# mLSTM attention and mixture of experts: scores over one head's 32 rows in four row blocks

### Which function is being tuned?

```python
def _mlstm_head(q, k, v, ig, fg):            # one head: q, k, v are 512 x 32
    log_fg = jax.nn.log_sigmoid(fg)
    cs = jnp.concatenate([jnp.zeros((1, 1), q.dtype), jnp.cumsum(log_fg, axis=0)], axis=0)
    fg_mat_full = cs - cs.T
    log_fg_matrix = jnp.where(ltr, fg_mat_full[1:, 1:], -jnp.inf)      # ltr: lower triangle
    log_D = log_fg_matrix + ig.T
    max_log_D = jnp.max(log_D, axis=-1, keepdims=True)
    D = jnp.exp(log_D - max_log_D)
    C = (q @ (k.T / jnp.sqrt(DH))) * D
    normalizer = jnp.maximum(jnp.abs(C.sum(-1, keepdims=True)), jnp.exp(-max_log_D))
    return C / (normalizer + EPS) @ v
# x + rms-normed heads of layernorm(x) against ctx; then layernorm and
# 32 experts, one a token, at most 80 tokens each (silu(x Wg) * (x Wu)) Wd, added to x
```

### What was edited?

The scores of each head contract over that head's 32 rows alone, straight from `qT` and `kT`. Head `g * 4 + t` uses row block `t` and writes to bank `t`, columns `g * 128` on; one chunk's scores so take half of each of four banks, in place of two whole banks, and wait for the multiply of the chunk before. `qm`, its memset and its 64 copies are gone. The order of the heads in `decay` is now `t, g`; `store_m` writes `mrows` in that order, with two DMAs for a sequence in place of one.

```diff
-            def spread_queries(n):
-                ...
-                for h in range(HG):
-                    r = slice(h * HD, (h + 1) * HD)
-                    sp.dma_start(qm[r, n % 2, :, h, :], qT[r, :, chunk(n)]).then_inc(qm_in[n % 2], 16)
-
-            spread_queries(0)
-            spread_queries(1)
 ...
             def store_m(f):
                 sp.wait_ge(m_ready, f + 1)
                 for b in range(f * HB, (f + 1) * HB):
                     r = b % HB * NH
-                    sp.dma_start(mrows[b].rearrange("c (h i) -> h c i", h=NH),
-                                 neg_row[r:r + NH, :].rearrange("h (c i) -> h c i", c=CH)).then_inc(m_in[b], 16)
+                    for g in range(G):
+                        sp.dma_start(mrows[b].rearrange("c (t g i) -> g t c i", g=G, i=P)[g],
+                                     neg_row[r + g * HG:r + (g + 1) * HG, :].rearrange("h (c i) -> h c i", c=CH)
+                                     ).then_inc(m_in[b], 16)
 ...
             for n in range(2, NT):
-                spread_queries(n)
 ...
-            nc.gpsimd.memset(qm[:], 0.0).then_inc(zeros_set, 1)
 ...
             def scores(n):
-                pe.wait_ge(qm_in[n % 2], 16 * HG * (n // 2 + 1))
-                if n >= 2:
-                    pe.wait_ge(c_ready, n - 1)
+                if n == 0:
+                    pe.wait_ge(qk_copied, NT)
+                else:
+                    pe.wait_ge(c_ready, n)
                 for g in range(G):
-                    last = nc.tensor.matmul(pq[:, 2 * (n % 2) + g, :], kT[:, g, chunk(n)],
-                                            qm[:, n % 2, g].rearrange("p h i -> p (h i)"), start=True, stop=True)
+                    for t in range(HG):
+                        r = slice(t * HD, (t + 1) * HD)
+                        last = nc.tensor.matmul(pq[:, t, g * P:(g + 1) * P], kT[r, g, chunk(n)], qT[r, g, chunk(n)],
+                                                start=True, stop=True)
                 last.then_inc(scores_done, 1)
 ...
             def decay_scores(n):
-                V.scalar_tensor_tensor(out=decay[:, n % 5, :],
-                                       in0=pq[:, 2 * (n % 2):2 * (n % 2) + 2, :].rearrange("p g i -> p (g i)"),
-                                       scalar=float(HD) ** -0.5, in1=decay[:, n % 5, :],
+                v = decay[:, n % 5, :].rearrange("p (t x) -> p t x", t=HG)
+                V.scalar_tensor_tensor(out=v, in0=pq[:, :, 0:G * P], scalar=float(HD) ** -0.5, in1=v,
                                        op0=ALU.mult, op1=ALU.mult).then_inc(c_ready, 1)
```

More of the change, by code:

```diff
@@ L96, in build @@
         sq = sb("sq", [P, 2, NH, HD])
-        qm = sb("qm", [P, 2, G, HG, P])
         xt = sb("xt", [P, 2, D])
@@ L221, in build @@
         zeros_set, wg_ready = sem("zeros_set"), sem("wg_ready")
-        qm_in = [sem(f"qm_in{i}") for i in range(2)]
         coef_ready = sem("coef_ready")
@@ L285, in store_base @@
                 sp.dma_start(out_t[:, n, :], base[:, n % 2, :]).then_inc(base_out[n % 2], 16)
-            def spread_queries(n):
-                if n == 0:
-                    sp.wait_ge(zeros_set, 2)
-                sp.wait_ge(qk_copied, n + 1)
-                if n >= 2:
-                    sp.wait_ge(scores_done, n - 1)
-                for h in range(HG):
-                    r = slice(h * HD, (h + 1) * HD)
-                    sp.dma_start(qm[r, n % 2, :, h, :], qT[r, :, chunk(n)]).then_inc(qm_in[n % 2], 16)
-            spread_queries(0)
-            spread_queries(1)
             def store_m(f):
@@ L305, in store_m @@
                     r = b % HB * NH
-                    sp.dma_start(mrows[b].rearrange("c (h i) -> h c i", h=NH),
-                                 neg_row[r:r + NH, :].rearrange("h (c i) -> h c i", c=CH)).then_inc(m_in[b], 16)
+                    for g in range(G):
+                        sp.dma_start(mrows[b].rearrange("c (t g i) -> g t c i", g=G, i=P)[g],
+                                     neg_row[r + g * HG:r + (g + 1) * HG, :].rearrange("h (c i) -> h c i", c=CH)
+                                     ).then_inc(m_in[b], 16)
             def load_m(n):
                 b, c = divmod(n, CH)
-                sp.wait_ge(m_in[b], 16)
+                sp.wait_ge(m_in[b], 16 * G)
                 if n == 4:
@@ L396, in _ @@
             pool.wait_ge(ones_set, 1)
-            pool.wait_ge(zeros_set, 2)
+            pool.wait_ge(zeros_set, 1)
             mask_m(0)
@@ L521, in decay_of @@
                 for h in range(NH):
-                    v = decay[:, n % 5, h * P:(h + 1) * P]
+                    k = h % HG * G + h // HG
+                    v = decay[:, n % 5, k * P:(k + 1) * P]
                     last = nc.scalar.activation(v, v, ACT.Exp,
@@ L723, in outputs @@
                 for h in range(NH):
-                    last = nc.tensor.matmul(pown[:, h * H1:h * H1 + CW], decay[:, n % 5, h * P:(h + 1) * P],
+                    k = h % HG * G + h // HG
+                    last = nc.tensor.matmul(pown[:, h * H1:h * H1 + CW], decay[:, n % 5, k * P:(k + 1) * P],
                                             ve[:, n % 4, h * H1:h * H1 + CW], start=True, stop=True)
@@ L948, in running_max @@
                     for b in range(HB):
-                        dve.wait_ge(m_in[b], 16)
+                        dve.wait_ge(m_in[b], 16 * G)
                 V.tensor_scalar(neg_row[0:R, :], m_row[0:R, :], -1.0, None, ALU.mult).then_inc(m_ready, 1)
```

### What does the profiler show before the change?

The page is one execution under the profiler, slowest core; times in us unless marked ns, Lnnn a source line. Parts: engine busy times, 40 slices in busy tenths (PEclk is TensorE's granted clock), DMA queues, the critical chain, the costliest instruction groups (busy, mean ns, idle before and its releaser), DMA issues.

```text
span 273.6 us, 5033 instructions
## 1 busy us (share of the span) xinstructions
PE 228.9 (84%) x1588; PEld 193.9 (71%) x1588; DVE 174.4 (64%) x497; ACT 105.6 (39%) x285; POOL 125.0 (46%) x129
## 2 busy tenths in 40 slices
PE   0899786646996996998894759899999999999990
PEld 1899754533884765676573659899999999999980
DVE  3683836799899899999989640354454454454430
ACT  1246479946376685679433350000100100100100
POOL 6230033232364463524788173245645655655642
PEclk9999999996899799799898559999999999999998
DMA  7950089799879775141821053775969796990000
GB/s 211 351 165 2 5 292 336 232 310 242 284 229 305 238 245 184 36 123 58 290 99 40 0 172 115 155 232 162 323 232 329 239 369 222 375 358 21 22 26 17
DMA packets 37722, 52.30 MB, mean 191 GB/s; under 512 B 6435, under 2 KB 22314, under 8 KB 37696
## 3 DMA queue, kind: packets, MB, share of 16 engines
q1 hardware_dynamic: 35392, 47.86, 55.6%
q0 software_dynamic: 2304, 4.12, 4.4%
HBM read 40.92 MB, written 9.58 MB: 185 GB/s over the span
## 4 chain that ended last, share of the span: by engine, by line
PE 54%; DVE 24%; ACT 7%; issue 6%; DMA 3%; POOL 3%; SPq 1%; POOLq 1%; DVEq 0%; ACTq 0%
PE pq L842 22%; PE pq L850 10%; PE pq L694 3%; PE pown L638 3%; POOL small L417 3%; ACT decay L523 3%; PE pstate L859 2%; DVE rowsX L1119 2%; DVE hs L1115 2%; DVE st L1123 2%; PE pq L679 2%; DMA rowsX<-in_x_dram 2%; DVE small L1061 1%; DMA decay<-mrows 1%; PE pown L725 1%
## 5 line engine op out<-in xcount | busy, mean ns | idle before, releaser
L842 PE MATMUL pq<-qkT,W 128*128 128x96 f32 x512 | 65.9, 282 | 0.0
L842 PEld LDWEIGHTS pq<-qkT,W 128*128 128x128 f32 x512 | 64.2, 199 | 0.1
L456 POOL DMA_INDIRECT out_dram<-qkT x32 | 29.2, 912 | 43.9 <-DVE qkT L1267 43.6
L625 ACT ACTIVATE qkT<-pq 128x160 f32<-128x160 f32 x32 | 9.7, 303 | 91.0 <-PE pq L842 91.0
L523 ACT ACTIVATE decay<-decay,tok 128x128 f32<-128x128 f32 x128 | 39.0, 388 | 1.0 <-POOL decay L393 1.0
L1258 DVE TENSOR_TENSOR qkT<-pq,qkT 128x160 f32<-128x160 f32 x32 | 10.4, 324 | 45.0 <-ACT qkT L625 45.0
L694 PE MATMUL pq<-qm,qkT 128*128 128x512 f32 x64 | 35.8, 687 | 0.0
L393 POOL TENSOR_SCALAR_AFFINE_SELECT decay<-decay 128x1024 f32<-128x1024 f32 x16 | 17.5, 1092 | 38.5 <-DMA decay<-mrows 38.5
L850 PE MATMUL pq<-W,qkT 128*80 128x256 f32 x128 | 32.8, 380 | 0.0
L417 POOL TENSOR_TENSOR small<-small,cst 128x16 f32<-128x16 f32 (+1 forms) x9 | 23.9, 2662 | 19.1 <-DVE small L1064 19.1
L725 PE MATMUL pown<-ve,decay 128*128 128x96 f32 x256 | 30.9, 274 | 1.2 <-ACT ve L511 1.2
(11 more groups left out here) (147 smaller groups left out, 372.0 us busy)
## 6 DMA issues: line engine op xcount, KB each, us to landing
decay<-mrows SPq DMA_DIRECT2D x16, 512.0 KB, 5.2
W<-in_L_ffn_w_gate_dram SPq DMA_DIRECT2D x32, 256.0 KB, 4.0
W<-in_L_ffn_w_up_dram SPq DMA_DIRECT2D x32, 256.0 KB, 4.2
W<-in_L_ffn_w_down_dram SPq DMA_DIRECT2D x32, 256.0 KB, 4.9
xbuf<-xinit SPq DMA_DIRECT2D x1, 2600.0 KB, 13.7
qkT<-xbuf SPq DMA_DIRECT2D x7, 325.0 KB, 3.7
qm<-qkT SPq DMA_DIRECT2D x64, 32.0 KB, 2.7
out_dram<-base SPq DMA_DIRECT2D x16, 128.0 KB, 2.1
```

Source lines behind the costliest of these rows:

```text
L456: nc.gpsimd.indirect_dma_start(out=out_rows, out_offset=bass.IndirectOffsetOnAxis(ap=erow[0:C, d % NR, D + 3:D + 4].bitcast(U32), axis=0), ...
L842: last = nc.tensor.matmul(o_, w, extT[:, e % 2, g, :], start=(g == 0), stop=(g == G - 1))
```

### How long did it take before?

| what | value |
|---|---|
| median of three runs | 275.86 us (274.14 to 277.78) |
| the profiled execution | 275.44 us, span 273.6 us |
| PE, PEld busy | 228.9 us (84%), 193.9 us (71%) |
| DVE busy | 174.4 us (64%) |
| ACT, POOL busy | 105.6 us (39%), 125.0 us (46%) |
| L694 PE MATMUL `pq<-qm,qkT` x64 | 35.8 us, mean 687 ns |
| DMA issues `qm<-qkT` | x64, 32 KB each, 2.7 us to landing |

### What happened to the run time?

Change in run time: +0.91%.

| | before | after |
|---|---|---|
| median | 275.83 us (20 runs, 272.64 to 278.67) | 279.5 us (20 runs, 275.48 to 284.91) |
| ratio | | 1.0091, 95% interval 1.0057 to 1.0125 |
| profiled execution, span | 275.44 us, 273.6 us | 276.92 us, 275.0 us |
| granted clock over the span | 0.933 | 0.895 |
| PE busy | 228.9 us | 219.4 us |

The kernel became slower by 0.9%, clear of its interval; 273.5 us had been forecast. The ratio leaves out runs more than 1.5% above the fastest of their kernel, of which the changed one has many; the medians of all runs differ by 1.3%.

A forecast was written before the change was run, and what follows sets the result against it. VectorE was taken as nearest to a bound, idle 4.8 us of 75 in the loop. 275.9 us, less 3.0 for shorter scores, plus 0.6 for stores, gave 273.5 us, between 269.5 and 277.

The forecast's parts named there:

- 1.15 us a chunk: TensorE's scores in each of 16 chunks: from 1.88 us to 0.73 us, 18 us of TensorE in all.
- the granted clock of 0.87 to 0.91 in the loop: TensorE's clock in the four stretches from 65 to 140 us, noted beside VectorE's idle time; no term used it.
- the 18 us forecast: TensorE time to be removed from the scores over 16 chunks, at 1.15 us a chunk.
- The row blocks do overlap: Scores, read from the warm-up ahead of the experts: sixteen records of 32 rows by 128 columns take 0.73 us together.
- The one way to a slower kernel that it named: Scores exposed after each multiply, VectorE waiting 0.73 us in 15 chunks: about 284.5 us; slower had chance 0.08.
- the single buffer: Scores wait for the previous chunk's multiply; VectorE's state, combine and norm work outlasts 0.73 us, so mostly nothing is exposed.
- The stores of the row maxima: Ahead of the first loads: four stores in place of two, whose issue takes 0.64 us; 0.6 us more.
- The 3 us to be won by shorter scores: Loop: gain counted from shorter scores, capped by VectorE's 4.8 us idle, part of which waits for other things.
- VectorE's idle time: From 65 to 140 us: 4.8 us of 75, taken as the cap on what shorter scores can bring back.
- The step to the 3 us: Scores' 3% of the chain, about 8 us, shrunk as 0.73 to 1.88 to 5 us, capped at 4.8; 3 counted.

### Why was the prediction wrong?

The prediction said 273.5 us, 0.8% faster, with a range of 269.5 to 277 us. Measured were 279.5 us and a ratio of 1.0091 (1.0057 to 1.0125): outside the range, and on the other side.

**The main cause.** With short scores TensorE's clock is at its lower level in work that VectorE waits for. In two turns of the loop, those in which TensorE also counts tokens for the experts, the clock falls to 1.2 GHz soon after TensorE has paused. Before, the scores of that turn followed the pause and ran for 3.0 and 3.6 us, the clock rose to 2.4 GHz behind them, and the sixteen matmul records that multiply the decayed scores with the values took 1.92 us. With scores of 0.7 to 1.2 us TensorE paused once more behind them, 1.7 and 2.3 us, until VectorE had placed the tokens. In the first of the two turns the clock was low from ahead of the scores to behind the values' matmuls; in the second it was still 1.00 up to 138 us and fell only behind the second pause, to 0.50 from 139 to 142 us. The values' matmuls took 3.57 and 3.29 us, and VectorE waited 3.7 us for them in place of 0.5. Five constant matmuls put behind the scores of these two chunks alone brought the ratio from 1.0091 to 0.9983 (0.9937 to 1.0030). Half of the scores left out of the kernel before, in the same two chunks and nowhere else, made that kernel slower by 1.5% (0.7 to 2.3%). The Trainium skill, TensorE: Matmul & The Clock Gate, "What's actually happening", puts it so: "the default state is throttled, and activity releases the throttle"; the traces agree in that the lower level follows TensorE's pauses, with a granted clock of 0.50 from 112 to 116 us in the changed kernel and 0.72 in the one before, where the long scores left no such pause.

**Which step failed.** The prediction took 1.15 us a chunk out of TensorE and held all other durations as they were. It had noted the granted clock of 0.87 to 0.91 in the loop, and used it for nothing. But the rows of the kernel before show the same matmuls at both levels: scores of 1.88 us in one chunk and of 2.98 in another. So TensorE's work was not only a cost; in places it was what brought the clock back. A sum that takes work away from an engine whose clock follows its work needs a term for the work that then runs at the lower clock. Here that term was 3.2 us in the two turns, against 2.2 us won up to the eighth chunk. TensorE's busy time shows it too: the scores' own went from 35.8 to 14.0 us, more than the 18 us forecast, but that of the whole span fell by 9.5 us only, as other matmuls took longer (the values' together 36.2 us in place of 30.9).

**What held.** The row blocks do overlap: sixteen records in 0.73 us at the upper clock, as the prediction had read from the warm-up. The one way to a slower kernel that it named was that VectorE would wait for the scores behind each multiply, at 284.5 us; it does not: no wait of VectorE for the scores shows in the changed kernel. So the single buffer was judged rightly there, while the way that did make the kernel slower was not named. With the buffer's wait put into the kernel before by itself the kernel was slower by 0.8% (0.4 to 1.2%), with query copies that the change no longer has; what the wait costs inside the change stays open.

**Terms that were off.** The stores of the row maxima were to cost 0.6 us; they take 1.30 us of issue in place of 0.64, as the forecast had it, but the first load behind them starts no later (33.80 us in place of 34.09) and the first multiply is only 0.11 us later. The 3 us to be won by shorter scores were 2.2 us of lead by the eighth chunk, and 1.7 us of these came from two operations of VectorE that no longer ran beside a mask of GpSimd (2.81 us together before, 1.10 us after), which the prediction did not have: it looked for the gain in VectorE's idle time, and most of it came out of VectorE's busy time, by luck of what ran beside what. About 0.5 us are left for the scores. (The step to the 3 us has a slip that changes nothing: 8 us shrunk in the ratio of 0.73 to 1.88 leave 3.2 us and free 5.) With the clock held by constant matmuls from the fifth chunk on, the change took 0.9888 (0.9826 to 0.9950) of the time of the kernel before. So a gain of the forecast size was there to be had, and the clock had taken it back; but that kernel has the two faster operations too (0.43 and 0.67 us), and that shorter scores by themselves would gain 0.8% is not shown.

### What carries over to other kernels?

Before work is taken off TensorE, look at its granted clock stretch by stretch and mark what runs behind each of its pauses: if the work to be removed is what brings the clock back ahead of something another engine waits for, its removal is paid for there. Where TensorE waits anyway, a few constant matmuls into an unread part of a bank can have the clock back in time; put ahead of work that another engine waits for they cost their own time (behind every chunk's scores the kernel was slower than before the change by 0.7%, from the fifth chunk on faster by 1.1%). Judge by the rows at the two levels, not by the mean clock: with constant matmuls in two chunks 0.907 over the span gave the time of the kernel before, whose clock was 0.933.

### What did the runs show of the hardware?

A kernel became slower by 1.5% because half of the score columns were left out in two of sixteen chunks; sixteen unchanged matmuls took 1.92 us at one clock level and 3.57 us at the other. And the time of a VectorE operation depends on what GpSimd does beside it: a product of two operands of 264 elements took 1.23 us when it began beside a mask of 1,024 elements, and 0.43 us when it began as the mask ended. Both stretched operations ended 0.3 to 0.5 us behind the mask that they ran beside, while the multiply, which reads one operand from PSUM, took 1.23 us beside a mask as well. On this the Trainium skill, GPSIMD Engine Reference, "Specifications", has GpSimd's SBUF interfaces shared with VectorE, with contention for VectorE instructions with two SBUF inputs, among others; the rows agree, both stretched operations being of that kind.
